# Shared down projections in plain fp32, a shorter one-hot routine, deeper tile buffers and a new order of the row sums

### Which function is being tuned?

```python
# first mixture; xt is the layer-normed x, [1024, 256]
probs = softmax(xt @ w_router)                      # 16 experts
top_w, top_i = top_k(probs, 4); top_w /= sum(top_w)
cw = zeros(T, 16).at[token, top_i].add(top_w)
g = silu(einsum('td,edh->teh', xt, we1)) * einsum('td,edh->teh', xt, we3)   # h = 128
moe_out = einsum('teh,ehd->td', g * cw[:, :, None], we2)
shared = silu(xt @ ws1) * (xt @ ws3) @ ws2          # hidden 512
x = x + tanh(g_ffn[0]) * (shared / 5 + moe_out * 4 / 5)
# second attention (int8 fake quantization of x, wq and wp), then the second mixture:
shared = silu(x @ shared_gate_w) * (x @ shared_up_w) @ shared_down_w        # hidden 512
x = x + tanh(g_ffn[1]) * (shared + routed_sum)      # routed: top 1 of 8 experts
```

### What does the change do?

The down projections of the shared experts use the fp32 hidden tile and fp32 weights directly: the high and low hidden tiles, their semaphores and the work that wrote them go, and the split of the weights covers 512 columns instead of 768. The one-hot of the tile number is written by one instruction for all 32 copies, and the token number moves into the other one-hot. The tile loop gets six x and four y buffers, and the low parts of weight units 2 and 3 move from GpSimd to VectorE. VectorE's order after the tile loop changes.

```diff
@@ buffers @@
-    XBUF, YBUF = 4, 2
+    XBUF, YBUF = 6, 4
...
-        UW = KC * P * 2 + D
+        UW = KC * P * 2
...
+        wd = [place(SM + 12288 + 1024 * u, f"wd{u}", [P, D]) for u in range(U0S + U1S)]
...
-                sp.dma_start(w[:, 2 * KC * P:], d).then_inc(s_wld[u % 2], 16)
+                sp.dma_start(wd[u][:], d).then_inc(s_wld[u % 2], 16)
@@ GpSimd @@
-            low_hidden(0)
-            keys_low(0)
-            low_hidden(1)
-            for c in range(1, C):
+            for c in range(C):
                 keys_low(c)
...
-                if i in (8, 16):
-                    split_weights(1 + i // 8)
...
-            low_hidden(N0)
             split_weights(U0S + 2)
-            low_hidden(N0 + 1)
@@ ScalarE @@
                 if u >= U0S:
-                    act.wait_ge(s_dn, N0)
+                    act.wait_ge(s_up, N0)
...
                 if n >= 2:
-                    act.wait_ge(s_hl, half_free(n))
+                    act.wait_ge(s_dn, half_free(n))
                 nc.scalar.activation(hF[i][:], ps[:, 2 * i, :], ACT.Silu).then_inc(s_sil, 1)
-            def hidden_high(n):
-                i = half_buf(n)
-                act.wait_ge(s_h, n + 1)
-                if n >= 2:
-                    act.wait_ge(s_dn, half_free(n))
-                nc.scalar.copy(hH[i][:], hF[i][:]).then_inc(s_hh, 1)
...
@@ VectorE @@
+                nc.vector.tensor_tensor(at_tile[:], tile_idx[:].unsqueeze(1).to_broadcast([P, CK, TILES0]),
+                                        bc(tile4[:], TILES0), ALU.is_equal)
...
                 for q in range(c * TOPK0, (c + 1) * TOPK0):
-                    nc.vector.tensor_scalar(at_tile[:, q, :], tile_idx[:], tile4[:, q:q + 1], token_idx[:, c:c + 1],
-                                            ALU.is_equal, ALU.mult)
-                    ins = nc.vector.tensor_scalar(at_pos[:, q, :], pos_idx[:], pos4[:, q:q + 1], None, ALU.is_equal)
+                    ins = nc.vector.tensor_scalar(at_pos[:, q, :], pos_idx[:], pos4[:, q:q + 1], token_idx[:, c:c + 1],
+                                                  ALU.is_equal, ALU.mult)
...
-            def low_hidden(n):
-                i = half_buf(n)
-                dve.wait_ge(s_hh, n + 1)
-                dve.wait_ge(s_hl, n)
-                if n >= 2:
-                    dve.wait_ge(s_dn, half_free(n))
-                nc.vector.tensor_tensor(hL[i][:], hF[i][:], hH[i][:].bitcast(F32), ALU.subtract).then_inc(s_hl, 1)
...
+            def low_weights(u):
+
+                dve.wait_ge(s_whi, u + 1)
+                w = u % 4
+                nc.vector.tensor_tensor(wlo[w][:], wraw[u % 2][:], whi[w][:].bitcast(F32), ALU.subtract)\
+                    .then_inc(s_wlo, 1)
...
+                if i in LOW_AT:                      # LOW_AT = (8, 16)
+                    low_weights(2 + LOW_AT.index(i))
             hidden(2)
             hidden(3)
-            low_hidden(2)
             experts_out(0)
-            low_hidden(3)
             combine(3)
             hidden(4)
+            hidden(5)
             experts_out(1)
-            low_hidden(4)
-            hidden(5)
+            int8_spread()
             experts_out(2)
-            low_hidden(5)
-            int8_spread()
+            combine(5)
             hidden(6)
-            combine(5)
+            hidden(7)
             experts_out(3)
-            low_hidden(6)
-            hidden(7)
             dve.wait_ge(s_moe, HC)
             norm_stats(0, HC).then_inc(s_lnst, 1)
-            low_hidden(7)
@@ TensorE, down_pair (down_unit alike) @@
-                pe.wait_ge(s_hl, n + 1)
+                pe.wait_ge(s_h, n + 1)
...
-                        i, w = half_buf(v), ORDER[v][0] % 4
-                        ins = three(ps[:, 4 + col // BANK, col % BANK:col % BANK + D], hH[i][:, f], hL[i][:, f],
-                                    whi[w][:, wd], wlo[w][:, wd], v < n, v == n)
+                        ins = nc.tensor.matmul(ps[:, 4 + col // BANK, col % BANK:col % BANK + D],
+                                               hF[half_buf(v)][:, f], wd[ORDER[v][0]][:], start=v < n, stop=v == n)
```

More of the change, by code:

```diff
@@ L197, in program @@
         SM = BIG + 65536
-        UW = KC * P * 2 + D
[L199 to L204, removed]
+        UW = KC * P * 2
+        wraw = [place(SM + 2048 * i, f"wraw{i}", [P, UW]) for i in range(2)]
+        whi = [place(SM + 4096 + 2048 * i, f"whi{i}", [P, UW], F32R) for i in range(2)]
+        wlo = [place(SM + 8192 + 2048 * i, f"wlo{i}", [P, UW], F32R) for i in range(2)]
+        wd = [place(SM + 12288 + 1024 * u, f"wd{u}", [P, D]) for u in range(U0S + U1S)]
+        hF = [place(SM + 20480 + 2048 * i, f"hF{i}", [P, HALF]) for i in range(2)]
         QT = place(SM + 24576, "QT", [P, HP, T], F16)
-        TB = SM + 30720
+        TB = SM + 24576
         WKVT = place(TB, "WKVT", [P, KC, 2 * D])
@@ L211, in program @@
         x0 = [place(TB + 1024 * i, f"x0_{i}", [P, D]) for i in range(XBUF)]
[L212 to L215, removed]
+        x0T = [place(TB + 6144 + 1024 * i, f"x0T{i}", [P, KC, P]) for i in range(2)]
+        g0 = [place(TB + 8192 + 512 * i, f"g0_{i}", [P, P]) for i in range(2)]
+        h0T = [place(TB + 9216 + 512 * i, f"h0T{i}", [P, P]) for i in range(2)]
+        y0 = [place(TB + 10240 + 1024 * i, f"y0_{i}", [P, D]) for i in range(YBUF)]
         xt = [place(TB + 1024 * i, f"xt{i}", [P, D]) for i in range(2)]
@@ L228, in program @@
         OT = place(LA + 8192, "OT", [P, BANK])
-        whi += [place(LA + 6144 * i, f"whi{2 + i}", [P, UW], F32R) for i in range(2)]
-        wlo += [place(LA + 3072 + 6144 * i, f"wlo{2 + i}", [P, UW], F32R) for i in range(2)]
+        whi += [place(LA + 4096 * i, f"whi{2 + i}", [P, UW], F32R) for i in range(2)]
+        wlo += [place(LA + 2048 + 4096 * i, f"wlo{2 + i}", [P, UW], F32R) for i in range(2)]
         def part(ap, dt):
@@ L304, in program @@
         s_h = sem("s_h")
-        s_hh = sem("s_hh")
-        s_hl = sem("s_hl")
         s_dn = sem("s_dn")
@@ L415, in program @@
                  [(u, t) for u in range(U0S + 2, 2 * U0S) for t in range(NHALF)]
+        LOW_AT = (8, 16)
         WEIGHTS_AT = (22, 30)
@@ L595, in split_weights @@
                                         ALU.subtract).then_inc(s_wlo, 1)
-            def low_hidden(n):
-                i = n % 2
-                pool.wait_ge(s_hh, n + 1)
-                nc.gpsimd.tensor_tensor(hL[i][:], hF[i][:], hH[i][:].bitcast(F32), ALU.subtract).then_inc(s_hl, 1)
             nnewt = [0]
@@ L822, in hidden_silu @@
                 if n >= 2:
-                    act.wait_ge(s_hl, half_free(n))
+                    act.wait_ge(s_dn, half_free(n))
                 nc.scalar.activation(hF[i][:], ps[:, 2 * i, :], ACT.Silu).then_inc(s_sil, 1)
-            def hidden_high(n):
-                i = half_buf(n)
-                act.wait_ge(s_h, n + 1)
-                if n >= 2:
-                    act.wait_ge(s_dn, half_free(n))
-                nc.scalar.copy(hH[i][:], hF[i][:]).then_inc(s_hh, 1)
             hidden_silu(0)
-            hidden_high(0)
             act.wait_ge(s_rtT, 1)
@@ L838, in _ @@
             hidden_silu(1)
-            hidden_high(1)
             act.wait_ge(s_lsub, 1)
@@ L871, in _ @@
             hidden_silu(3)
-            hidden_high(2)
             copy_out("wq", 0, WQT[:], kc_view(D), BF16)
-            hidden_high(3)
+            hidden_silu(4)
             copy_out("wp", 0, WPT[:], kc_view(D), BF16)
-            for n in range(4, N0):
+            for n in range(5, N0):
                 hidden_silu(n)
-                hidden_high(n)
             def queries_high(c):
@@ L966, in _ @@
             tail(B - 1, 0)
-            hidden_high(N0)
             split_weights(U0S + 2)
@@ L971, in _ @@
             tail(B - 1, 2)
-            hidden_high(N0 + 1)
             act.wait_ge(s_lsub, 2)
@@ L1003, in _ @@
                 nc.scalar.copy(yt[i % 2][:], ps[:, 6, 0:D]).then_inc(s_yt, 1)
-            hidden_high(NT0)
             hidden_silu(NT0 + 1)
-            hidden_high(NT0 + 1)
         @block.vector
@@ L1563, in _ @@
                     combine(N0 + 1)
-                    low_hidden(N0 + 2)
                 nc.vector.tensor_scalar(XN[:, c, :], XN[:, c, :], score[:, c:c + 1], None, ALU.mult).then_inc(s_xs, 1)
@@ L1574, in _ @@
                 combine(n - 1)
[L1575 to L1581, removed]
+                if n == N0 + 4:
+                    low_weights(U0S + 3)
             combine(NT0 - 1)
@@ L1602, in _ @@
             hidden(NT0)
-            low_hidden(NT0)
             hidden(NT0 + 1)
-            low_hidden(NT0 + 1)
             for n in (NT0, NT0 + 1):
@@ L1729, in down_pair @@
             def down_pair(n):
-                pe.wait_ge(s_hl, n + 1)
+                pe.wait_ge(s_h, n + 1)
                 if n > 1:
                     pe.wait_ge(s_comb, combined(n - 2))
-                wd = slice(2 * KC * P, UW)
                 for m in range(CH):
@@ L1746, in down_unit @@
```

(7 more changed lines are left out.)

### What does the profiler show before the change?

The page is one execution under the profiler, slowest core; times in us unless marked ns, Lnnn a source line. Parts: engine busy times, 40 slices in busy tenths (PEclk is TensorE's granted clock), DMA queues, the critical chain, the costliest instruction groups (busy, mean ns, idle before and its releaser), DMA issues.

```text
span 544.3 us, 7523 instructions
## 1 busy us (share of the span) xinstructions
PE 397.7 (73%) x2316; PEld 271.6 (50%) x2316; DVE 311.9 (57%) x851; ACT 196.9 (36%) x392; POOL 185.8 (34%) x255
## 2 busy tenths in 40 slices
PE   2332789488898899494235977979767899999980
PEld 1210557366676677473022543535566555655570
DVE  4999259933355542289886558775669522222243
ACT  2662565512332323032043854655442211221120
POOL 9432563445554432776143702041305000000023
PEclk9955699868999999797555999999979999999996
DMA  7907800033354485732160040010711111111014
GB/s 227 326 9 230 263 0 2 10 88 107 116 146 127 117 131 176 232 100 87 46 263 1 1 156 1 1 45 15 253 57 59 48 40 39 40 45 53 29 40 135
DMA packets 46760, 52.56 MB, mean 97 GB/s; under 512 B 5018, under 2 KB 41634, under 8 KB 46723
## 3 DMA queue, kind: packets, MB, share of 16 engines
q1 hardware_dynamic: 42162, 39.62, 22.3%
q0 software_dynamic: 4560, 12.46, 9.5%
HBM read 38.83 MB, written 13.24 MB: 96 GB/s over the span
## 4 chain that ended last, share of the span: by engine, by line
PE 44%; DVE 34%; issue 8%; DMA 4%; POOL 4%; ACT 4%; POOLq 0%; DVEq 0%
PE ps L2094 9%; PE ps L1623 7%; PE ps L1833 6%; PE ps L2113 4%; PE ps L1849 4%; DVE mx L1414 4%; PE ps L1984 2%; PE ps L1638 2%; PE ps L1639 2%; PE ps L1640 2%; DVE X L1265 2%; DVE at_tile L1248 2%; DMA x<-tokens,src_i 2%; DVE X L1287 1%; DVE at_pos L1250 1%
## 5 line engine op out<-in xcount | busy, mean ns | idle before, releaser
L651 POOL DMA_INDIRECT x<-tokens,src_i x47 | 45.3, 963 | 39.6 <-PE ps L1623 32.3
L2094 PE MATMUL ps<-WG,xtT 128*128 x120 | 56.4, 593 | 0.5 <-ACT xtT L986 0.5
L1833 PE MATMUL ps<-W,x0T 128*128 x188 | 51.3, 398 | 1.9 <-issue 1.9
L1414 DVE TENSOR_REDUCE mx<-ps 128x4 f32<-128x1024 f32 x32 | 38.6, 1220 | 19.1 <-PE ps L1941 19.0
L708 POOL DMA_INDIRECT XN<-expert_out,slot_i x8 | 8.1, 1012 | 105.1 <-DMA expert_out<-yt 103.0
L1588 DVE TENSOR_TENSOR ht<-QC,ps 128x512 f32<-128x512 f32 x15 | 10.3, 686 | 54.1 <-ACT QC L995 54.1
L1833 PEld LDWEIGHTS ps<-W,x0T 128*128 128x128 f32 x188 | 37.4, 201 | 7.5 <-issue 2.2
L947 ACT ACTIVATE PT<-ps 128x1024 f32<-128x1024 f32 x32 | 32.7, 1026 | 23.1 <-PE ps L1963 23.0
L662 POOL DMA_INDIRECT y<-expert_out,slot_i x32 | 31.9, 996 | 24.2 <-DMA expert_out<-y 14.7
L1347 DVE COPY h0T<-ps 128x128 f32<-128x128 f32 x47 | 13.7, 292 | 44.4 <-PE ps L1623 44.4
L1984 PE MATMUL ps<-PT,V 128*32 128x256 f32 x256 | 34.1, 385 | 3.2 <-DVE X L1457 2.0
(11 more groups left out here) (317 smaller groups left out, 949.6 us busy)
## 6 DMA issues: line engine op xcount, KB each, us to landing
WG<-in_L_ffn_gate_up_proj SPq DMA_DIRECT2D x8, 1024.0 KB, 7.4
W<-in_L_ffn_we SPq DMA_DIRECT2D x48, 128.0 KB, 2.9
expert_out<-y SPq DMA_DIRECT2D x47, 128.0 KB, 2.5
WD<-in_L_ffn_down_proj SPq DMA_DIRECT2D x8, 512.0 KB, 8.3
dispatched<-QXT SPq DMA_DIRECT2D x1, 1920.0 KB, 8.1
xt<-dispatched SPq DMA_DIRECT2D x15, 128.0 KB, 2.2
expert_out<-yt SPq DMA_DIRECT2D x15, 128.0 KB, 1.7
wraw<-in_L_ffn_ws SPq DMA_DIRECT2D x12, 128.0 KB, 4.1
```

The source lines that it names most:

```text
L651: nc.gpsimd.indirect_dma_start(out=x0[i % XBUF][:], out_offset=None, in_=xn_d.ap(), in_offset=bass.IndirectOffsetOnAxis(ap=src0_i[:, i:i + ...
L1414: nc.vector.tensor_reduce(mx[:, c2, 4 * q:4 * q + 4].rearrange("p (i two) -> p two i", two=2), ps[:, bank:bank + 2, :].rearrange("p a (i m ...
L1833: ins = nc.tensor.matmul(ps[:, i % 2, 0:2 * P], x0T[i % 2][:, k, :], W0[:, e, k, :], start=(k == 0), stop=(k == KC - 1))
L2094: ins = nc.tensor.matmul(ps[:, 2 * (i % 2) + half, :], xtT[i % 2][:, k, :], WG[:, e, k, half * I1:(half + 1) * I1], start=(k == 0), stop=( ...
```

### How long did it take before?

| | us |
|---|---|
| median of 3 runs | 551.46 |
| lowest, highest | 546.63, 554.07 |
| the profiled execution, its own time | 546.01 |
| its span in the profile | 544.3 |
| TensorE busy in the span | 397.7 |
| VectorE busy | 311.9 |
| ScalarE busy | 196.9 |
| GpSimd busy | 185.8 |

### What happened to the run time?

| | before | after |
|---|---|---|
| median, us | 550.75 (4 runs) | 527.95 (4 runs) |
| lowest, highest | 546.63, 554.07 | 526.91, 529.21 |
| the profiled execution, its own time | 546.01 | 526.91 |
| its span | 544.3 | 525.2 |

What follows compares the result with a forecast made beforehand. No engine but the order of waits was taken to bound the changing stages. Routing 3, tile loop 10, after the loop 7 and second mixture 2.5 sum to 22.5 us, from 551.5 to 529 us, range 518 to 540.

Steps and rivals of the forecast that it cites:

- the order of waits decides: Stages that change: no engine bounds them, the order of waits does; the whole gain was put at 22.5 us.
- Routing: Before the tile loop: source products stand behind the last keys, so the loop starts about 3 us earlier.
- a shorter first down pair: Routing on TensorE: this alone shortens the stream ahead of the source products, giving the 3 us.
- VectorE's saving on the one-hots of the slots: Routing: about 8 us of VectorE's one-hot work from 87.4 to 103.9 us goes.
- Tile loop: Gathered tiles: two GpSimd split stalls go, about 4 us each, plus about 2 of ScalarE's store waits: 10 us.
- the deeper buffers: Tile loop: six x buffers help end the stalls; four y buffers take ScalarE's store waits, about 2 us.
- After the loop: Up to the first norm: TensorE's 7.05 us wait goes, GpSimd's gathers then bound; 6 to 8 us, 7 taken.
- The price of the down products: TensorE's down pairs: plain fp32 takes two passes per product instead of three, 3.4 instead of 5.1 us a pair.
- Second mixture: Before its first tile: two cheaper down units and one low part gone give 2.5 us.
- the two down units: Second mixture, before the slots and the first tile: 0.85 us saved on each.
- The slower side: Tile loop: denser work lowers TensorE's granted clock; 25 of 47 tiles 1.6 us slower would mean 569 us.
- The sum: Whole kernel: 3 + 10 + 7 + 2.5 gives 22.5 us, from 551.5 to 529 us.

### Why was the prediction right, and which steps of it were wrong?

The change made the kernel 4.1% faster: 550.75 to 527.95 us (ratio 0.9591, interval 0.9519 to 0.9662), where 529 was forecast. The main cause is that the shared experts no longer make high and low parts of their hidden tiles. Those parts were no cost on TensorE. They stood in the orders of ScalarE, VectorE and GpSimd ahead of other work, and once behind a gathered sum that waits for memory. With the plain fp32 down projections alone, and so without these parts, the kernel took 534.33 against 548.68 us, 2.9% less by the ratio: about two thirds of the gain. With the plain products but all the high and low parts still made, it gained nothing (551.38 against 549.96 us). Most of the rest is the stall of the tile loop: with the split of two weight units moved from GpSimd to VectorE alone it took 544.78 against 548.68 us, 0.9% less. The new order of VectorE's sums was not run alone; the stretch it touches took 33.4 us in the kernel with the old order and no low parts and 33.8 us in the kernel after, so no gain of it is seen.

- **That the order of waits decides, and no engine's load.** Right. TensorE's busy time stayed at 397 us while the time fell by 23.
- **Routing, 3 us forecast, 4.7 between the two profiles, 3.4 to 5.3 with others of the same code.** Right that the source products stand behind the keys, and that most of VectorE's saving is hidden. The reason given for the earlier keys, a shorter first down pair, was wrong: that pair got longer, from 3.0 to 3.5 us. The plain down projections alone moved the first gather from 105.28 to 102.95, and the missing high and low parts did it. At 35 to 40 us two VectorE instructions took 2.17 instead of 2.71 us each beside a shorter split on GpSimd. ScalarE reached the router's exponential 1.95 us earlier (72.86 instead of 74.81), most of it because it no longer writes the high hidden part ahead of it. And four one-hots of the router picks took 0.90 instead of 2.43 us on VectorE, without a low part on GpSimd beside them. VectorE's saving on the one-hots of the slots was also mis-sized, 8 us forecast and about 4 measured (16.5 us became 12.5): one of each pair goes, but the other, with the token number in it, takes 302 ns instead of 243 (medians). It mattered for 1.2 to 1.6 us only: the one-hots alone brought the first gather to 104.06.
- **Tile loop, 10 us forecast, 6.5 measured** (from the first to the last up product 95.3 and 88.9 us). The stall was read rightly: eight tiles took 18.4 us with one and 14.3 without. Its size was not. Two stalls at about 4 us make 8, and with the split on VectorE as the only edit the loop fell by 5.6, to 89.75 us: TensorE went from one tile to the next in 4.1 us at each stall instead of 1.6, and only behind the first did slow passes add about 1 us (1.40 and 1.28 us for four passes instead of 0.86). In the kernel after, such slow passes are back behind the first int8 pause, 1.46 and 1.22, and cost 1.3 us in the pace of the tiles, which the sum did not have. So the deeper buffers, 2 us in the sum, show as 0.9 net; without the slow passes that is about 2. They do not hide the stall: with the split left on GpSimd but six x and four y buffers the first 17 tiles took 32.6 us, as with four and two (32.5), against 29.7 in the kernel after, and the kernel took 530.96 us.
- **After the loop, 7 us forecast, 5.8 measured.** The wait was read rightly: VectorE wrote the low part of hidden half 3 behind the first gathered sum, and TensorE stood 7.05 us for it. With that one low part written first, TensorE's pair started 6.2 us earlier, but the norm only 2.45 us, because the next low part made it wait again. What would bound the norm then was wrong: not GpSimd's gathers, but the chain from the first gathered sum and its combination over hidden half 4, the up products, the down pair and hidden half 7. The size is uncertain: the kernel after with the split put back on GpSimd has the same code here and took 36.3 us for this stretch instead of 33.8, a gain of 3.2.
- **The price of the down products was the wrong step.** "A pair takes 3.4 instead of 5.1 us" set fp32r passes at TensorE's lower clock (0.21 us, read just after the gap) against plain fp32 passes at the higher one (0.215). At equal clock it is 0.12 against 0.215 us a pass, 3.0 against 3.45 us a pair. This gain stood in three of the four stages of the forecast. With plain products and everything else kept the kernel took 551.38 against 549.96 us, ratio 1.0042 (1.0007 to 1.0076): 0.4% slower. The clock levels are those that the Trainium skill names in "TensorE: Matmul & The Clock Gate", Part 1, 1.2 and 2.4 GHz, and the trace agrees, 0.215 and 0.41 us for the same plain pass.
- **Second mixture, 2.5 us forecast, 2.2 measured.** Right in size, wrong in part: the two down units were to give 1.7 us, and the one ahead of the slots took 3.2 us instead of 2.7, both at the low clock. A low part of 0.6 us is gone from VectorE, as forecast. Of what came in place of the 1.7 us, one piece can be read: the router's twelve products took 0.11 instead of 0.21 us each, as TensorE no longer stood 2.96 us ahead of the turn in front of them. The rest was not traced.
- **The slower side.** TensorE's granted clock was not brought down by the denser loop: it was 0.92 in it before and 0.93 after.
- **The sum.** By stages of the two profiles 19.1 us were won, where 22.5 were forecast. The forecast time comes so near the measured one because it was subtracted from the median: the profiled execution of before, 546.01 us, lay 4.7 us under its median, that of after 1.0 under. So the closeness is partly luck, and in which stage the other 3.7 us were won is not known.

### What carries over to other kernels?

- Dropping a precision split is worth what its helper instructions cost in the orders of the other engines. Price the products themselves at the same granted clock before you count them as a gain; a pass read just behind a gap may be twice as long as the same pass elsewhere.
- A helper operation in the in-order program of the engine that issues gathers stalls the whole pipeline when it waits for a third engine. Move it. More buffers did not hide it here: GpSimd waited 6.9 instead of 4.4 us for the same copy of ScalarE, and TensorE lost 1.6 us at each stall in either case.
- When you swap one operation ahead of a wait, look for the next of its kind: the wait comes back there.

### What did the runs show of the hardware?

Two VectorE instructions got 2.2 times as long while GpSimd worked beside them. The timelines of before, VectorE and then GpSimd:

```profile
32.73 1.23 DVE L1137 TENSOR_TENSOR QC<-CV,W 128x1024 bf16<-128x1024 f32 x1
...
35.32 2.71 DVE L1136 TENSOR_TENSOR CV<-CV,W 128x1024 f32<-128x1024 f32 x1
38.06 2.71 DVE L1137 TENSOR_TENSOR QC<-CV,W 128x1024 bf16<-128x1024 f32 x1
...
34.93 4.76 POOL L594 TENSOR_TENSOR wlo<-wraw,whi 128x768 fp32r<-128x768 f32 x2 [8.12 <-ACT whi L757]
```

And of after, where the split covers 512 columns:

```profile
35.33 2.17 DVE L1106 TENSOR_TENSOR CV<-CV,W 128x1024 f32<-128x1024 f32 x1
37.53 2.17 DVE L1107 TENSOR_TENSOR QC<-CV,W 128x1024 bf16<-128x1024 f32 x1
...
34.72 3.89 POOL L592 TENSOR_TENSOR wlo<-wraw,whi 128x512 fp32r<-128x512 f32 x2 [7.91 <-ACT whi L743]
```

The same two instructions took 1.24 us each without GpSimd, 2.71 beside 4.76 us of its work and 2.17 beside 3.89. That gave 1.1 us of the gain ahead of anything that the prediction looked at. The four one-hots of the router picks likewise took 2.43 us together beside a low part on GpSimd before and 0.90 after, a factor of 2.7. The Trainium skill, "SBUF — State Buffer", section "Who interferes with whom", says that a VectorE instruction with two inputs in SBUF contends with a GpSimd instruction that reads SBUF. Both traces agree.

TensorE's granted clock in the first 76 us differs between profiles of one program part: from 30 to 52 us it was 0.50 of full speed in the profile of before and 1.00 in that of after, with the same 40 products there. Of the eight profiles four have the one and four the other. What decides it stays open.
